# A decoder layer on eight cores: the first residual from the transposed x, at the start of the accumulators

## The diff under test

The host gives the transposed x in the order of the tiles, sequences 0, 2, 1, 3, where it was in the order of the sequences; the projections read it through a view that restores the order of the sequences. The residual of a tile becomes four float32 matmuls, with a 128x128 block of the transposed x as the weights and the unit matrix times 256 as the moving side; the first of them begins the accumulator, so the output projection never does. They stand at 90.00 and 122.00 in the order: behind the last projection unit of group 0, and behind the fourth of group 1. The second copy of x is not loaded, and the load of the context, which writes over x, waits for the residuals and no longer for the fourth group's keys.

```diff
-ONCE = {"residual_0": 636.165, "residual_1": 734.445, "mask": 1.56, ...
+ONCE = {"residual_0": 90.00, "residual_1": 122.00, "mask": 1.56, ...
...
+        def by_sequence(columns):
+            return columns.rearrange("p (t a q) -> p a t q", t=TILES, q=SEQ)
...
-                if g == 2:
-                    sp.dma_start(r2[:], x_nat).then_inc(res_in, 16)
                 if g == 3:
-                    sp.wait_ge(k_rotated, g + 1)
+                    sp.wait_ge(residual_added, TILES)
                     sp.dma_start(c32, ctx_nat).then_inc(ctx_in, 16)
...
-                        nc.tensor.matmul(out, lhs, xh[:, c, :], start=True, stop=False)
-                        m = nc.tensor.matmul(out, lhs, xl[:, c, :], start=False, stop=True)
+                        nc.tensor.matmul(out, lhs, by_sequence(xh[:, c, :]), start=True, stop=False)
+                        m = nc.tensor.matmul(out, lhs, by_sequence(xl[:, c, :]), start=False, stop=True)
...
                     pe.wait_ge(consts, 1)
-                    pe.wait_ge(res_in, 16)
-                    nc.tensor.matmul(acc[j][:], ident_unit[:], r2[:, j, :], start=False, stop=False)
+                    pe.wait_ge(xl_ready, 2)
+                    for k in range(KC):
+                        ins = nc.tensor.matmul(acc[j][:, k * P:(k + 1) * P], x32[:, k, j * P:(j + 1) * P], ident_unit[:],
+                                               start=(k == 0), stop=False)
+                    ins.then_inc(residual_added, 1)
...
-                        begin, end = g == 0 and h == 0, g == NKV - 1 and h == REP - 1
-                        nc.tensor.matmul(acc[j][:], oh[:, par, j, h, :], high, start=begin, stop=False)
+                        end = g == NKV - 1 and h == REP - 1
+                        nc.tensor.matmul(acc[j][:], oh[:, par, j, h, :], high, start=False, stop=False)
...
-            "x_t": x[core].reshape(TOK, KC, P).transpose(2, 1, 0),
-            "x_nat": x[core][by_tile].reshape(TILES, P, HID).transpose(1, 0, 2),
+            "x_t": x[core][by_tile].reshape(TOK, KC, P).transpose(2, 1, 0),
```

More of the change, by code:

```diff
@@ L105 @@
 BEGIN = (0.00, 96.30, 195.20, 293.42, 391.70, 489.90, 588.23, 686.58)
-ONCE = {"residual_0": 636.165, "residual_1": 734.445, "mask": 1.56, "context": 793.36, "context_turned": 959.65, "context_low": 858.63, "context_turned_low": 902.04}
+ONCE = {"residual_0": 90.00, "residual_1": 122.00, "mask": 1.56, "context": 793.36, "context_turned": 959.65, "context_low": 858.63, "context_turned_low": 902.04}
 def order(*names):
@@ L169, in copied_before, with decoder_layer @@
     return sum(v < u for v in COPIED)
-def decoder_layer(nc, w_qkv, w_out, s_qkv, s_out, s_parts, x_t, x_nat, ctx_nat, ctx_tr, w_ffn, a_gate, a_up, a_down,
+def decoder_layer(nc, w_qkv, w_out, s_qkv, s_out, s_parts, x_t, ctx_nat, ctx_tr, w_ffn, a_gate, a_up, a_down,
                   table_d, mask_d, ident_d, out_d):
@@ L276, in decoder_layer @@
         x_in = [sem("x_in0"), sem("x_in1")]
-        res_in, const_in, scale_in, s32_in = sem("res_in"), sem("const_in"), sem("scale_in"), sem("s32_in")
+        residual_added = sem("residual_added")
+        const_in, scale_in, s32_in = sem("const_in"), sem("scale_in"), sem("s32_in")
         ctx_in, ctx_turned_in, small_in = sem("ctx_in"), sem("ctx_turned_in"), sem("small_in")
```

## The program it belongs to

```python
x = _layernorm(x + _L0_attn_ref(x, ...))            # 32 heads of 128, 8 key/value heads, rotary, causal, 4-bit codes
x = _layernorm(x + _L0_xattn_ref(ctx_4096, x, ctx_4096))
x = _layernorm(x + _L0_ffn_ref(x, Wg, Wu, Wd, ag, au, ad))   # 512 -> 1376 -> 512, silu gate
```

## Where the time went without the edit

| what | value |
|---|---|
| median of 3 runs | 216.61 us |
| the profiled execution: its time, its span | 215.74 us, 213.9 us |
| spans of the 8 cores | 210.3 to 213.9 us |
| TensorE busy / VectorE busy / ScalarE busy | 183.5 / 168.3 / 139.4 us |
| L867, the residual: 4 records of 592 ns, first and last start | 106.0 and 121.8 us |
| L859 and L860, the projections: 384 matmuls | 48.7 and 48.6 us busy |
| L892, float32 scores of group 0, 16 records from 28.90 us | 1.89 us |
| load of the second copy of x, 512 KB, issue to landing | 19.0 us |
| granted TensorE clock, mean; from 40 to 175 us | 0.959; 1.00 |

### Profiler output for the unedited kernel

One profiled execution on the slowest core, in us unless ns is written; L12 is line 12 of the kernel. 1 busy time (PEld: TensorE's weight loads), 2 busy tenths in 40 slices (PEclk: granted clock), 3 DMA queues, 4 the chain that ended last, 5 costly groups with the idle time before them and its releaser, 6 DMA issues.

```text
span 213.9 us, 4558 instructions; the slowest of 8 cores (210.3 to 213.9 us)
## 1 busy us (share of the span) xinstructions
PE 183.5 (86%) x1532; PEld 126.1 (59%) x1532; DVE 168.3 (79%) x368; ACT 139.4 (65%) x369; POOL 86.9 (41%) x99
## 2 busy tenths in 40 slices
PE   7178495879999999999999997899699888999970
PEld 2045273665766756766776755444377776787840
DVE  0458989899999999999989997356998986443384
ACT  2516649869879599598688597941699874433420
POOL 8305446255273473462362354327478731000002
PEclk9857998899999999999999999999999999999996
DMA  4999999999999999999992600003999950000002
GB/s 118 165 173 171 167 170 229 150 204 209 179 157 147 181 221 154 209 237 170 167 261 52 193 5 0 3 0 61 147 159 156 191 108 0 3 0 3 0 3 98
DMA packets 8086, 26.84 MB, mean 125 GB/s; under 512 B 1184, under 2 KB 1632, under 8 KB 8064
## 3 DMA queue, kind: packets, MB, share of 16 engines
q0 software_dynamic: 3744, 14.81, 41.5%
q1 hardware_dynamic: 3696, 11.35, 23.8%
q10 hardware_dynamic: 624, 0.39, 1.0%
HBM read 40.77 MB, written 0.59 MB: 193 GB/s over the span
## 4 chain that ended last, share of the span: by engine, by line
PE 72%; DVE 8%; issue 6%; ACT 6%; DMA 4%; POOL 2%; POOLq 0%; DVEq 0%; ACTq 0%
PE ring L859 11%; PE ring L860 10%; PE ps_s L892 6%; PE acc L877 5%; PE acc L879 5%; PE acc L878 5%; DMA w<-in_w_qkv 4%; PE ps_o L921 3%; PE acc L1016 2%; PE acc L989 2%; PE ring L967 2%; ACT prob L522 2%; PE acc L1017 2%; PE ring L1008 2%; PE ring L1007 2%
## 5 line engine op out<-in xcount | busy, mean ns | idle before, releaser
L859 PE MATMUL ring<-xh,w 128*128 128x256 f16 x192 | 48.7, 289 | 14.6 <-issue 8.5
L659 DVE SCALAR_TENSOR_TENSOR part<-ring,sc_qkv,part 128x256 f32<-128x256 f32 x96 | 45.1, 476 | 4.5 <-ACT part L503 3.9
L860 PE MATMUL ring<-xl,w 128*128 128x256 f16 x192 | 48.6, 289 | 0.0
L503 ACT ACTIVATE part<-ring,sc_qkv 128x256 f32<-128x256 f32 x48 | 22.9, 477 | 28.5 <-PE ring L860 28.3
L428 POOL TENSOR_TENSOR q_rot<-q_rot,q_sw 128x512 f32<-128x512 f32 x16 | 20.6, 1286 | 41.8 <-ACT q_sw L531 32.5
L859 PEld LDWEIGHTS ring<-xh,w 128*128 128x128 f16 x192 | 20.2, 105 | 27.0 <-issue 16.4
L350 POOL TENSOR_TENSOR q_js<-q_all,table 128x512 f32<-128x512 f32 x16 | 20.3, 1269 | 24.6 <-DVE q_all L659 23.9
L877 PE MATMUL acc<-wo,oh 128*128 128x512 f16 x64 | 24.3, 379 | 0.1
L879 PE MATMUL acc<-wo,ol 128*128 128x512 f16 x64 | 24.3, 379 | 0.0
L878 PE MATMUL acc<-wo_low,oh 128*128 128x512 f16 x64 | 24.3, 379 | 0.0
L860 PEld LDWEIGHTS ring<-xl,w 128*128 128x128 f16 x192 | 19.8, 103 | 4.3 <-issue 0.7
(11 more groups left out here) (143 smaller groups left out, 461.1 us busy)
## 6 DMA issues: line engine op xcount, KB each, us to landing
s_rows<-s_parts SPq DMA_DIRECT2D x8, 1024.0 KB, 18.7
w<-in_w_qkv POOLq DMA_DIRECT2D x6, 768.0 KB, 15.9
wo<-in_w_out POOLq DMA_DIRECT2D x8, 512.0 KB, 18.6
w<-in_w_ffn POOLq DMA_DIRECT2D x5, 768.0 KB, 18.5
w<-in_w_qkv POOLq DMA_DIRECT2D x6, 256.0 KB, 13.0
x<-in_x_t SPq DMA_DIRECT2D x2, 256.0 KB, 5.9
r<-in_x_nat SPq DMA_DIRECT2D x1, 512.0 KB, 19.0
x<-in_ctx_nat SPq DMA_DIRECT2D x1, 512.0 KB, 13.5
```

Source lines behind the costliest of these rows:

```text
L503: nc.scalar.activation(part[:, n % 3, 0, :], ring[2 * n % RING][:, 0:TOK], ACT.Copy, scale=sc_qkv[:, g, i, 0:1]).then_inc(act_scaled, 1)
L659: nc.vector.scalar_tensor_tensor(out, ring[(2 * n + c // 2) % RING][:, c % 2 * TOK:(c % 2 + 1) * TOK], sc_qkv[:, g, block_i, c:c + 1], par ...
L859: nc.tensor.matmul(out, lhs, xh[:, c, :], start=True, stop=False)
L860: m = nc.tensor.matmul(out, lhs, xl[:, c, :], start=False, stop=True)
```

## Forecast, written ahead of the run

TensorE and VectorE were taken to bound the kernel together around the removed matmuls. 216.6 - 1.15 (late residuals gone) + 0.05 (early matmuls) = 215.5 us, between 214.7 and 216.6; faster by over 0.2% with 0.72.

## On the chip

New time over old: 0.9948, so faster.

The changed kernel took 214.9 us, the median of 20 runs, beside 216.18 us of the kernel before; the ratio is 0.9948, with a 95% interval of 0.993 to 0.9965. That is 1.1 us less, between 0.8 and 1.5. The profiled execution took 215.74 us, the same as the profiled one of before, and its slowest core spans 213.9 us, the same too; single executions differ by that much.

A forecast was written before the change was run, and what follows sets the result against it.

The forecast's parts named there:

- The first residual costs 0.58 us and not its 0.86 us: Tile 0's residual, between 100 and 115 us: 0.86 us of TensorE costs 0.58 us of time, VectorE's queue limiting the rest.
- The second residual costs the same 0.58 us: Last such turn of a group of heads: the second residual taken at the same 0.58 us, about 1.15 us gone together.
- What the turns lose, the time loses: Late turns to kernel time: the about 1.15 us gone there is taken in full off 216.6 us.
- The early matmuls take 0.9 us a tile and fit almost: Behind projections of groups 0 and 1: eight records need about 0.9 us, before 1.12 and 0.91 us idle; 0.05 us charged.
- The load that goes and the context load that moves: DMA: the 512 KB load that goes relieves a stretch TensorE does not wait on, the context load replaces it; zero.
- The strongest danger: Projections: x read in 64-column pieces might cost 5 ns on each of 384 matmuls, 1.9 us, giving 217.4 us; slower 0.16.

## Afterwards

### Why the forecast size came out, and which of its steps did not

The kernel became faster by 0.52% (0.9948, 0.993 to 0.9965), 216.18 to 214.9 us. The main cause is where the residual's matmuls stand. Two effects of the place add up. The last two turns of the attention (a turn is the way from one group's scores to the next group's) lose 0.91 us on the slowest core, as the residual stood there in TensorE's full queue (14.64 us busy from 100 to 115 us). And matmuls placed in the pauses between 20 and 27 us keep TensorE's clock from falling there, about 1 us from the first projection to the scores of group 1 (31.91 to 30.88 us, the mean of eight cores in one execution of each kernel). Neither gave the whole by itself. With the residual only left out, the kernel stood at 1.0002 of before (0.997 to 1.0034) although its turns were as short; with only the early matmuls added to the kernel before, useless ones, it stood at 0.9968 (0.9946 to 0.9989). With the four matmuls of a tile put back at the late place it stood at 1.0017 (0.9988 to 1.0046), so it is the place that pays and not the new form, the way x is read or the load that went.

- *The first residual costs 0.58 us and not its 0.86 us, because VectorE's queue limits the rest.* Right: the turn went from 15.36 to 14.81 us, and VectorE from 14.41 to 14.85 us busy of 15.
- *The second residual costs the same 0.58 us.* Too much: 13.97 to 13.61 us, 0.36. In the last turn there are no next projections, and the scores of group 7 wait for the rotated keys, which VectorE finishes; TensorE idles about 1.5 us ahead of them. What is saved earlier in the turn is in part waited for there: that wait grew by 0.11 us, from 1.48 to 1.59. The turns gave 0.91 us where 1.15 were forecast.
- *What the turns lose, the time loses.* This step failed unseen. Without late residuals TensorE is idle for 1.59 us ahead of the scores of group 7, after less work than before, and then its clock fell to half on 13 of 24 cores of three such kernels: the changed one, and the two with the residual left out from the kernel before and from the changed one. With late residuals it fell on 3 of 24 (the kernel before, the one with the four matmuls put back late, and the one with the useless early matmuls). Such a core needs about 0.9 us longer to the end (83.4 against 82.5 us, medians of 16 and 48 cores). With seven dummy matmuls in that wait (in two kernels) it fell on none of 16 cores, and the kernel without the residual went from 1.0002 to 0.9948 of before (on different chips, with intervals that touch). In the changed kernel it fell on two of eight cores, one of which was the slowest: it was granted 0.54 from 129 to 136 us, where the others that fell had 0.76 to 0.81, and needed 85.05 us to the end. With the seven matmuls in its wait the changed kernel went from 0.9948 to 0.9912 of before, on another chip.
- *The early matmuls take 0.9 us a tile and fit almost, 0.05 us of cost.* They take 1.06 us; the 0.9 us came from the scores' records, which work on 64 columns and not on 128. They fit all the same, and the delay is zero (5.46 us over the stretch either way), but the sign of the term was wrong. Between 20 and 27 us the clock fell on 28 of 40 cores of the five kernels without these matmuls and on none of 24 of the three with them. A core on which it fell needs 0.7 to 0.9 us longer from the first projection to the scores of group 1 (in the mean 32.19 against 31.30 us, 31.39 against 30.68, with and without a later fall between 33 and 40 us). That later fall was not cured: it came on 30 of the 40 cores and on 12 of the 24.
- *The load that goes and the context load that moves are worth zero.* Right: without the residual the kernel with the second load stood at 1.0002 and the one without it at 1.0.
- *The strongest danger, reading x in pieces of 64 columns costs 5 ns a matmul.* It did not occur: the projections go at 0.11 us from start to start as before, a turn without a residual is 14.8 us in both.

So the size, 1.1 us forecast and 1.1 us measured, came out by luck, as errors cancel: a turn gain that was 0.2 us too high and partly given back through the clock after 129 us, and a clock gain at 20 to 27 us that was not seen. (The time itself, 214.9 us, is 0.6 below the 215.5 forecast, 0.4 of which is the start from 216.61, where 20 executions of before gave 216.18.) The profile before had both in view: a granted clock under 1.00 on several cores in those stretches, next to idle times of up to 1.1 us in the one and 1.5 us in the other.

The Trainium skill, "TensorE: Matmul & The Clock Gate", section "A second HAM failure mode: psum-queue depth-cycling", tells of a kernel in which "the PE micro-idles between MM groups frequently enough that HAM oscillates"; PE is TensorE and HAM the gate of its clock. The traces agree as to short pauses: on core 0 of before the waits between 14 and 27 us are 0.2 to 1.1 us long and the clock fell among them. The Trainium skill, same page, section "Part 1: The HAM clock gate", says that the number of matmuls that a kernel issues before its clock first rises varies from run to run. The traces agree: the eleven start-up matmuls of the kernel before begin at 1.19 us on every core and take 3.85 us together on core 7 and 4.88 us on core 6, as the time from start to start goes from 0.43 to 0.22 us behind the seventh on core 7 and behind none of them on core 6. The falls vary as well: five of eight cores running the same program fell between 20 and 27 us and three did not.

Open is a remainder. In the mean core span (the mean over all cores and executions) the removal alone gives 0.63 us and the early matmuls alone 0.44 us, together 1.07; the change gives 1.46 us. The numbers come from different chips, each mean is uncertain by about 0.1 us (an estimate from the scatter of the executions), and how the clock effects add was not tried.

### What to carry to other kernels

In a kernel in which TensorE's granted clock falls on some cores and not on others, the place of a matmul counts twice, by the time it takes and by the pause it fills: necessary work moved from a full stretch into the pauses of a thin one gains at both ends. Work taken away ahead of a wait can let the clock fall behind it; look at the granted clock of every core just after the wait, and, if it falls on some, fill the wait. Where the metric is the slowest of eight cores, judge by the mean over all cores and executions too: here it told a saving of 0.63 us that the slowest core hid.

### What the runs showed of the hardware

- Eight float32 records of 128x128 weights and 128 columns took 1.06 us at full clock, 275 ns a record, overlapping, the weight loads of 190 ns hidden; the two records of 128x512 they replace were 1.02 us.
- The clock can fall to half in a stretch whose longest idle time is 1.1 us: core 0 of before was granted 0.76 from 20 to 27 us. Core 4, on the same program with waits as long (0.4 to 1.1 us), kept 1.00 there, and core 5, the fastest with 210.3 us, was granted 1.00 from 15 to 200 us.
- A fall at either place cost most cores 0.7 to 0.9 us of their span; one core, granted 0.54 from 129 to 136 us, lost about 2.6 us (85.05 against 82.5 us to the end).
- Output matmuls of 512 columns start every 0.22 us at full clock and every 0.43 us at half.
- Adding work made the kernel faster, twice: by 0.3% at 20 us, and, in the kernel without the residual, from 1.0002 to 0.9948 of before at 127 us (the two ratios are from different chips, and their intervals touch).
